# Four-layer sequence block on one core: a third accumulation step placed between the first attention scores, and its two closing additions between the first group's row maxima

## The chip, the core and the metric

The kernel runs on one core of a Trainium2 chip. The metric is device time of one launch in microseconds (us). The engines are called by the names of the profile: PE is TensorE (matrix products), PEld its weight loads, DVE VectorE, ACT ScalarE, POOL GpSimd, SP SyncE (DMA issue). Each engine works through its own instruction list in order, and the engines wait for each other through semaphores that are written out by hand in the kernel.

## The reference

The input is `x` of 4 batches, 512 tokens and 256 features, with a condition vector of 64 per batch. Four layers follow each other; the change lies in the last one and in how the kernel lays batches over each other:

```python
# layers 0 to 2: conditioned layernorm, a bottleneck with per-batch weights, a gated quantised MLP
# layer 3, per batch:
n1 = ada_rmsnorm(x, t, ...)
q, k, v = heads of n1 @ W_q.T, n1 @ W_k.T, n1 @ W_v.T      # 16 heads of 16
attn = softmax(0.25 * q k^T)                               # 512 x 512 per head
x = x + a_alpha * ((attn v) @ W_o.T)
n2 = ada_rmsnorm(x, t, ...)
x = x + f_alpha * (silu(n2 @ gate_w.T) * (n2 @ hidden_w.T) @ out_w.T + out_b)   # 1024 hidden units
```

## The kernel before, in words

The four batches run one after the other: batch 0, a hardware loop over batches 1 and 2, and batch 3. Every engine has its own function `batch(b, last, first)` with the same stages, and the order of work inside an engine is the order of the code.

**Kept blocks.** The 1024 hidden units of the closing SwiGLU are 8 blocks of 128. Batches 0 to 2 do only five of them (`NOW`) at their end; the other three (`KEPT = 3`) are done in the next batch, in its first part, where PE would otherwise wait for DVE. Batches 1, 2 and 3 each do three kept blocks of the batch before. A kept block `k` goes through `kept_gate(k)` and `kept_hidden(k)` on PE, a Silu on ACT, the product with the hidden half on DVE (`kept_product`), a high part on ACT (`kept_high`) and a low part on POOL, or on DVE for the third block (`kept_low`), and then `kept_out(k, tiles)` on PE: three products of 128x256 for each of four token tiles, twelve in all, summed in PSUM banks 6 and 7. Behind the third block `kept_output(b, h)` on DVE adds the sums of each half `h` to the result (a multiplication out of PSUM, line 927, and an addition, line 931); the second one raises `d_outs` to `b * 2`, and SP then stores the result.

**Attention.** The 16 heads are 4 groups of 4. Each group has 16 maximum tiles (`max_tile(u)` on PE, line 1374, one product of 128x512 each), whose row maxima DVE takes (`maxima(u)`, line 1031); they are turned by PE (`turn_max`, line 1419), negated by ACT and DVE into two rows (`mrow`), and copied by DMA into the operands of the scores. Then 16 score tiles follow (`score_tile`, line 1436), which ACT turns into exponentials (line 713), and after every four of them one product with the values (`weigh(g, kb)`, line 1447, four products side by side, two rows of the profile each), summed in bank 6. `max_tile(u)` writes bank `u % 3`, so it waits until DVE has taken maximum `u - 3`. The first 21 maximum tiles of a batch (`FIRST_MAX = 16 + 5`, numbers 0 to 20) stand ahead of the first score; from there scores and further maximum tiles alternate, the numbers ahead of a score being given by `max_tiles(g, k)`: 21 before score 0, 22 and 23 before score 1, 24 before score 2, 25 and 26 before score 3, 27 before score 4, 28 and 29 before score 5, 30 before score 6. `weigh(0, 0)` stands behind score 6, and tile 31 behind it.

Since the values' product starts anew in bank 6, where a kept sum lies, its first call in a batch waits for the additions:

```python
def weigh(g, kb):
    pe.wait_ge(a_p, b * (NG * T * G) + (g * T + kb + 1) * G)
    if kb == 0 and g >= 1:
        pe.wait_ge(a_o, b * (NG + 1) + g)
    if kb == 0 and g == 0 and not first:
        pe.wait_ge(d_outs, b * 2)
```

The lines around the change are `max_tile` 1374, `kept_out` 1395 (its products are recorded on line 1214), `score_tile` 1436, `weigh` 1447, `maxima` 1031, `kept_output` 922 to 932, and the two loops that set the order, from 1059 on DVE and from 1482 on PE.

Of the kernel before, what the change touches and what calls it, by code (L numbers as in the profile page):

```python
# [30 lines left out]
T = L // P  # L31
# [51 lines left out]
def build(nc, x, cond_t, cond_blk, vec_w, alpha_w, vecs, out_b, hyp_base, hyp_bias, hyp_w,  # L83
          up_w, down_w, qk_w, vo_w, gh_w, out_w, out):
    ctx = ExitStack()
    with ctx:
# [66 lines left out]
        def keys_of(g):  # L153
            return kst[(g + 2) % 3]
# [115 lines left out]
        FIRST_MAX = G * T + LEAD  # L270

        def max_tiles(g, k):

            n = G * T * g + k + 1
            return min(NU, FIRST_MAX + n + min(n, 6) // 2)
# [498 lines left out]
        def _(v):  # L777
# [62 lines left out]
            def front_stats(f, first=None):  # L840

                if first is not None:
                    v.wait_ge(first, 16)
                else:
                    v.wait_ge(x_in, f * 16)
                for t in range(T):
                    v.bn_stats(bn[:, t, :], x_tok[:, t, :]).then_inc(d_bn, 1)
                v.wait_ge(d_bn, f * T + T)
                v.sem_inc(d_held, 1)
                for t in range(T):  # L850
                    ins = v.bn_aggr(mv[:, t, :], bn[:, t, :])
                ins.then_inc(d_mv, 1)
# [69 lines left out]
            def kept_output(b, h):  # L922

                if h == 0:
                    v.wait_ge(e_kept_out, b * KEPT)
                pair = slice(2 * h, 2 * h + 2)
                v.tensor_tensor(kept_z[:, pair, :], bank[KEPT_ACC[h]].rearrange("p (t d) -> p t d", t=2),
                                alpha[:, D:2 * D].unsqueeze(1).to_broadcast([P, 2, D]), ALU.mult
                                ).then_inc(d_kept_ff, 1)
                v.wait_ge(d_kept_ff, b * 2 + h - 1)  # L930
                v.tensor_tensor(x4_tok[:, pair, :], kept_z[:, pair, :], x4_tok[:, pair, :], ALU.add
                                ).then_inc(d_outs, 1)
# [6 lines left out]
            def batch(b, last, first=False):  # L939
# [18 lines left out]
                def alphas():  # L958
                    v.wait_ge(e_alpha, b + 1)
                    v.tensor_copy(alpha[:, :], bank[7]).then_inc(d_alpha, 1)  # L960
                    v.wait_ge(d_alpha, b + 1)
                    v.tensor_tensor(alpha_ob[:, :], alpha[:, D:2 * D], outb[:, :], ALU.mult)
                    if first:
                        v.wait_ge(vow_in, 16)
                    v.tensor_tensor(wo_alpha[:, :, :], vow[:, :, D:2 * D],
                                    alpha[:, 0:D].unsqueeze(1).to_broadcast([P, C, D]), ALU.mult
                                    ).then_inc(d_woalpha, 1)
# [56 lines left out]
                def maxima(u):  # L1024

                    g, k = u // (G * T), u % (G * T)
                    v.wait_ge(e_max, b * NU + u + 1)
                    if k == 0 and g >= 2:
                        v.wait_ge(e_maxT, b * NG + g - 1)
                    col = HEAD_ORDER[k // T] * T + k % T  # L1030
                    v.reduce_max(mx[:, g % 2, col:col + 1], bank[u % RING], AX.X).then_inc(d_max, 1)  # L1031

                def maxima_lo(g):
                    v.wait_ge(a_mrow, b * NG + g + 1)
                    v.scalar_tensor_tensor(mrow[1][:, :], bank[TURN_BANK[g]][0:G * T, 0:P], -1.0, mrow[0][:, :], ALU.mult,
                                           ALU.subtract).then_inc(d_mrow, 1)
# [22 lines left out]
                def kept_low(k):  # L1059
                    v.wait_ge(a_kept_hi, b * KEPT - KEPT + k + 1)  # L1060
                    subtract(kept_hh[k % 2][:, 1, :], hh[:, k % 2, :], kept_hh[k % 2][:, 0, :], d_kept_lo)
# [3 lines left out]
                for u in range(FIRST_MAX):  # L1065
# [3 lines left out]
                    if not first:  # L1069
# [3 lines left out]
                            kept_product(2)  # L1073
                        if u == G * T + 1:
                            kept_low(2)
                if not first:
                    for h in range(2):
                        kept_output(b, h)
                u = FIRST_MAX
                for g in range(NG):  # L1080
                    for k in range(T * G):
                        while u < max_tiles(g, k):
                            maxima(u)
                            u += 1
                        if g == 1 and k == ALPHA_OUT:
                            alphas()
                        if g + 1 < NG and k == TURN_MAX[g] + 1:
                            maxima_lo(g + 1)
                        if k == TURN_HEADS and g >= 1:
                            heads_out(g - 1)  # L1090
                        if k == 4 and g == NG - 1 and not last:
                            front_stats(b + 1)
# [84 lines left out]
        def _(pe):  # L1177
# [98 lines left out]
            def batch(b, last, first=False):  # L1276
# [118 lines left out]
                def kept_out(k, tiles):  # L1395

                    if k == 0:
                        pe.wait_ge(a_v, b * 2 + 2)
                    if k < 2:
                        pe.wait_ge(p_kept_lo, b * 2 + k - 1)  # L1400
                    else:
                        pe.wait_ge(d_kept_lo, b)
                    for t in tiles:
                        ins = product(bank[KEPT_ACC[t // 2]][:, (t % 2) * D:(t % 2 + 1) * D],
                                      lambda a, c: kept_hh[k % 2][:, a, P * t:P * t + P],
                                      lambda a, c: outw[a][:, NOW + k, :], range(1),
                                      start=(k == 0 and t % 2 == 0), stop=(k == KEPT - 1), skip=True)
                    if t == T - 1:
                        ins.then_inc(e_kept_out, 1)
# [17 lines left out]
                def score_tile(g, kb, i):  # L1427

                    k = (g * T + kb) * G + i
                    if k >= RING:  # L1430
                        pe.wait_ge(a_p, b * (NG * T * G) + k - RING + 1)
                    if kb == 0 and i == 0:
                        if g == 1:
                            pe.wait_ge(keys_ones, b * 2 + 2)
                        pe.wait_ge(rows_in, b * (NG * 32) + 32 * (g + 1))
                    pe.matmul(bank[3 + k % RING], keys_of(g)[0:SROWS, i // 2, P * kb:P * kb + P],  # L1436
                              qst[g % 3][0:SROWS, i, :], start=True, stop=True).then_inc(e_score, 1)
# [46 lines left out]
                for u in range(FIRST_MAX):  # L1484
                    max_tile(u)
                    if not first:
                        if u == 2:
                            kept_gate(1)
                        if u == 4:
                            kept_hidden(1)  # L1490
                        if u == 6:
                            kept_out(0, (0, 1))
                        if u == 7:
                            kept_out(0, (2, 3))
                        if u == 8:
                            kept_gate(2)
                        if u == 10:
                            kept_hidden(2)
                        if u == 12:
                            kept_out(1, (0, 1))  # L1500
                        if u == 13:
                            kept_out(1, (2, 3))
                    if u == G * T + 1:
                        turn_max(0)
                    if u == FIRST_MAX - 1 and not first:
                        kept_out(2, range(T))
                u = FIRST_MAX
                for g in range(NG):
                    for k in range(T * G):
                        while u < max_tiles(g, k):  # L1510
                            max_tile(u)
                            u += 1
                        if g == 1 and k == AT_ALPHA:
                            alphas()
                        score_tile(g, k // G, k % G)
                        if k == 2 and g >= 1:
                            weigh(g - 1, T - 1)
                        if k % G == 2 and k > G:
                            weigh(g, k // G - 1)
                        if g + 1 < NG and k == TURN_MAX[g]:  # L1520
                            turn_max(g + 1)
                        if k == TURN_HEADS and g >= 1:
                            turn_heads(g - 1)
                        if g == NG - 1:
                            if k == 7:
                                turn_out(0)
                            if 12 <= k < 12 + T:
                                attention_out(k - 12, 0)
# [134 lines left out]
```

## Time and profile before

| | |
|---|---|
| median of 3 runs | 754.28 us (752.54 to 757.0) |
| profiled execution: its own time | 751.72 us |
| profiled execution: span of the core | 749.9 us, mean granted TensorE clock 0.930 |
| PE busy | 643.5 us (86%) |
| DVE busy | 432.8 us (58%) |
| ACT busy | 393.6 us (52%) |
| chain that ended last | PE 65%, DVE 12%, DMA 9%, ACT 8% |

The span runs from the first to the last instruction of the core; 1.8 us of the execution's own time lie around it. Busy shares are means over stages with different limits; the chain that ended last is followed back from the last instruction through whatever released each step. The granted clock is 1.00 at 2.4 GHz and 0.50 at 1.2 GHz, TensorE's two levels; values between are means over a stretch that holds both.

### The profile page before, as it was taken

The page shows a single profiled execution, that of the slowest core. Times are in us where ns is not written, and L with a number is a line of the kernel's source. Part 1 is how long each engine was busy: PE and PEld are TensorE (multiplying, and loading weights), DVE is VectorE, ACT ScalarE, POOL GpSimd, SP SyncE. Part 2 cuts the span into 40 slices and gives each one's busy share as a digit, 9 for nine tenths or more (in the row PEclk, how much of TensorE's full clock was granted, in tenths as well). Part 3 has the DMA queues.
Part 4 walks back from the last instruction along what each step waited for, and adds up shares of the span by engine and source line. Part 5 has one row for each costly group of instructions (what it writes and reads, how often), then busy time and mean ns, then how long its engine had stood idle before and what let it go on. Part 6 is the DMA issues. An engine that isn't in the chain of part 4 may idle for free.

```text
span 749.9 us, 9940 instructions
## 1 busy us (share of the span) xinstructions
PE 643.5 (86%) x3426; PEld 431.1 (57%) x3426; DVE 432.8 (58%) x860; ACT 393.6 (52%) x748; POOL 59.1 (8%) x89
## 2 busy tenths in 40 slices
PE   2855698799979989899889989799799988899896
PEld 1411577354468767544478777544478776544585
DVE  0451595688165754877165755876275747783344
ACT  1432477156773564367764474267755573368710
POOL 2010220300000002200000003100000004000000
PEclk9966699689989999899999999799999999799999
DMA  8996330521000005220000005220000004220000
GB/s 286 381 379 222 113 112 29 105 38 31 2 0 1 1 19 104 63 44 3 0 1 3 1 29 105 51 44 3 0 1 1 1 15 91 51 44 2 1 1 29
DMA packets 34483, 45.12 MB, mean 60 GB/s; under 512 B 4736, under 2 KB 27392, under 8 KB 34304
## 3 DMA queue, kind: packets, MB, share of 16 engines
q1 hardware_dynamic: 29728, 31.32, 14.9%
q0 software_dynamic: 3488, 10.49, 4.9%
q10 hardware_dynamic: 1216, 2.66, 1.4%
q8 instruction: 30, 0.49, 0.3%
q14 instruction: 21, 0.17, 0.1%
HBM read 28.45 MB, written 3.15 MB: 42 GB/s over the span
## 4 chain that ended last, share of the span: by engine, by line
PE 65%; DVE 12%; DMA 9%; ACT 8%; issue 3%; SPq 2%; ACTq 1%; DVEq 0%
PE psum L1214 31%; PE psum L1374 9%; PE psum L1447 8%; PE psum L1436 7%; DVE mx L1031 3%; DMA arena<-in_hyp_w 3%; DMA kst<-split 2%; DMA early_pieces<-in_hyp_w 2%; PE psum L1475 2%; SPq L306 1%; PE psum L1200 1%; ACT arena L713 1%; PE psum L1302 1%; PE psum L1336 1%; DMA qst<-mrow_lo 1%
## 5 line engine op out<-in xcount | busy, mean ns | idle before, releaser
L713 ACT ACTIVATE arena<-psum 128x512 f32<-128x512 f32 x256 | 141.7, 600 | 88.7 <-PE psum L1436 87.5
L1031 DVE TENSOR_REDUCE mx<-psum 128x1 f32<-128x512 f32 x256 | 162.3, 683 | 41.5 <-PE psum L1374 41.2
L1374 PE MATMUL psum<-kst,qst 96*128 96x512 f32 x192 | 87.7, 507 | 21.1 <-DMA kst<-split 10.5
L1214 PE MATMUL psum<-act,ghw_hi 128*128 128x512 f32 (+1 forms) x288 | 93.8, 390 | 3.1 <-DVE act L832 1.7
L1436 PE MATMUL psum<-qst,kst 98*128 98x512 f32 x192 | 82.2, 450 | 2.2 <-ACT arena L713 1.3
L1374 PEld LDWEIGHTS psum<-kst,qst 96*128 96x128 f32 x192 | 42.5, 224 | 60.4 <-DVE mx L1031 35.7
L1214 PE MATMUL psum<-upw_hi,kst 128*128 128x512 f32 x256 | 72.4, 404 | 1.2 <-issue 1.2
L1447 PE MATMUL psum<-arena,vals 128*17 128x512 f32 x512 | 68.8, 609 | 1.3 <-ACT arena L713 1.0
L1214 PEld LDWEIGHTS psum<-act,ghw_hi 128*128 128x128 f32 x288 | 56.0, 204 | 14.7 <-DVE act L832 3.2
L433 POOL DMA_DIRECT2D kst<-split x36 | 17.7, 497 | 492.9 <-DMA kst<-split 412.0
L1214 PE MATMUL psum<-act,ghw_lo 128*128 128x512 f32 (+1 forms) x144 | 55.0, 385 | 0.0
L1214 PEld LDWEIGHTS psum<-upw_hi,kst 128*128 128x128 f32 x256 | 47.2, 192 | 11.0 <-issue 1.3
L1436 PEld LDWEIGHTS psum<-qst,kst 98*128 98x128 f32 x192 | 38.3, 205 | 24.4 <-ACT arena L713 16.5
L617 ACT ACTIVATE arena<-psum,stat 128x512 f32<-128x512 f32 x32 | 22.0, 686 | 43.5 <-PE psum L1214 43.5
L1214 PE MATMUL psum<-upw_lo,kst 128*128 128x512 f32 x128 | 40.6, 398 | 0.0
L1043 DVE RECIPROCAL rden<-psum 128x16 f32<-128x16 f32 (+1 forms) x20 | 4.7, 233 | 60.0 <-PE psum L1459 60.0
L1117 DVE TENSOR_TENSOR arena<-arena,psum 128x512 f32<-128x512 f32 x23 | 15.8, 688 | 39.8 <-ACT arena L739 39.8
L975 DVE SCALAR_TENSOR_TENSOR arena<-psum,stat,arena 128x512 f32<-128x512 f32 x32 | 23.9, 748 | 22.9 <-ACT arena L617 22.9
L1214 PE MATMUL psum<-outw_hi,split 128*128 128x256 f32 x184 | 34.3, 284 | 1.2 <-DVE split L832 1.2
L739 ACT ACTIVATE arena<-psum 128x512 f32<-128x512 f32 x23 | 13.8, 600 | 37.5 <-PE psum L1214 37.5
L1214 PEld LDWEIGHTS psum<-act,ghw_lo 128*128 128x128 f32 x144 | 29.4, 204 | 4.3
L1214 PEld LDWEIGHTS psum<-outw_hi,split 128*128 128x128 f32 x184 | 29.5, 188 | 3.2 <-DVE split L832 1.6
(184 smaller groups left out, 1075.3 us busy)
## 6 DMA issues: line engine op xcount, KB each, us to landing
early_pieces<-in_hyp_w SPq DMA_DIRECT2D x17, 512.0 KB, 9.3
arena<-in_hyp_w SPq DMA_DIRECT2D x15, 512.0 KB, 9.2
qst<-split SPq DMA_DIRECT2D x72, 64.0 KB, 3.4
kst<-split POOLq DMA_DIRECT2D x36, 128.0 KB, 3.6
arena<-in_up_w POOLq DMA_DIRECT2D x8, 256.0 KB, 5.6
arena<-in_x SPq DMA_DIRECT2D x4, 512.0 KB, 3.8
arena<-in_gh_w POOLq DMA_DIRECT2D x8, 256.0 KB, 3.5
out_x<-arena SPq DMA_DIRECT2D x8, 256.0 KB, 2.1
```

Source lines behind the costliest of these rows:

```text
L433: pool.dma_start(keys_of(g)[32 * k:32 * k + 32, :, :].bitcast(F32), src.bitcast(F32)).then_inc(keys_in[g % 3], 16)
L617: s.activation(gl[:, n % 2, :], bank[2 * (n % 2) + 1], ACT.Gelu, scale=stat[:, RS2, t:t + 1]).then_inc(a_gelu, 1)
L713: s.activation(probs[:, kb % 2, i, :], bank[3 + n % RING], ACT.Exp).then_inc(a_p, 1)
L739: s.activation(sg[:, f % 2, :], bank[gated_bank(f, last)], ACT.Silu).then_inc(a_silu, 1)
L975: v.scalar_tensor_tensor(hbuf[:, t % 2, 512 * j:512 * j + 512], bank[2 * (n % 2)], stat[:, RS2, t:t + 1], gl[:, n % 2, :], ALU.mult, ALU.m ...
L1031: v.reduce_max(mx[:, g % 2, col:col + 1], bank[u % RING], AX.X).then_inc(d_max, 1)
L1117: v.tensor_tensor(hh[:, f % 2, :], sg[:, f % 2, :], bank[gated_bank(f, last) + 1], ALU.mult).then_inc(d_hh, 1)
L1214: ins = pe.matmul(dst, lhs(a, c), rhs(z, c), start=start and n == 0, stop=stop and n == len(terms) - 1, skip_group_check=skip)
L1374: pe.matmul(bank[u % RING], qst[g % 3][0:KROWS, i, P * t:P * t + P], keys_of(g)[0:KROWS, i // 2, :], start=True, stop=True).then_inc(e_max, 1)
L1436: pe.matmul(bank[3 + k % RING], keys_of(g)[0:SROWS, i // 2, P * kb:P * kb + P], qst[g % 3][0:SROWS, i, :], start=True, stop=True).then_inc ...
L1447: ins = pe.matmul(bank[6][32 * i:32 * i + VW, :], vals[:, kb, G * g + i, :], probs[:, kb % 2, i, :], start=(kb == 0), stop=(kb == T - 1), ...
L1475: ins = pe.matmul(bank[1 + t // 2][:, D * (t % 2):D * (t % 2) + D], oT[:, c, P * t:P * t + P], wo_alpha[:, c, :], start=(c == 0 and t % 2 ...
```

## The change

In batches 1 to 3, PE no longer does all twelve products of the third kept block behind maximum tile 20. Six stand behind score 2 and six behind score 3. DVE no longer does the two kept additions behind maximum 20; the first half stands behind maximum 27 and the second behind maximum 29. Nothing is added or left out, and the semaphores and their values are the same.

```diff
@@ DVE
-                if not first:
-                    for h in range(2):
-                        kept_output(b, h)
                 u = FIRST_MAX
                 for g in range(NG):
                     for k in range(T * G):
                         while u < max_tiles(g, k):
                             maxima(u)
                             u += 1
+                        if g == 0 and not first:
+                            if k == 4:
+                                kept_output(b, 0)
+                            if k == 5:
+                                kept_output(b, 1)
@@ PE
                     if u == G * T + 1:
                         turn_max(0)
-                    if u == FIRST_MAX - 1 and not first:
-                        kept_out(2, range(T))
                 u = FIRST_MAX
...
                         score_tile(g, k // G, k % G)
+                        if g == 0 and not first:
+                            if k == 2:
+                                kept_out(2, (0, 1))
+                            if k == 3:
+                                kept_out(2, (2, 3))
                         if k == 2 and g >= 1:
                             weigh(g - 1, T - 1)
                         if k % G == 2 and k > G:
                             weigh(g, k // G - 1)
```

PE's order of batch 3 before, from the turn of the first group's maxima: three maximum tiles (18 to 20; products of `kst` and `qst`), the twelve kept products (`kept_even`), tile 21 and score 0.

```order
L1419 MATMUL psum<-ident,mx 16x128
L1374 MATMUL psum<-kst,qst 128x512 x3
L1214 MATMUL psum<-outw_hi,kept_even 128x256 x2
L1214 MATMUL psum<-outw_lo,kept_even 128x256
L1214 MATMUL psum<-outw_hi,kept_even 128x256 x2
L1214 MATMUL psum<-outw_lo,kept_even 128x256
L1214 MATMUL psum<-outw_hi,kept_even 128x256 x2
L1214 MATMUL psum<-outw_lo,kept_even 128x256
L1214 MATMUL psum<-outw_hi,kept_even 128x256 x2
L1214 MATMUL psum<-outw_lo,kept_even 128x256
L1374 MATMUL psum<-kst,qst 128x512
L1436 MATMUL psum<-qst,kst 128x512
```

PE's order of the change at the same place (lines are two higher in its program): score 2, six kept products, tiles 25 and 26, score 3, six kept products, tile 27.

```order
L1438 MATMUL psum<-qst,kst 128x512
L1216 MATMUL psum<-outw_hi,kept_even 128x256 x2
L1216 MATMUL psum<-outw_lo,kept_even 128x256
L1216 MATMUL psum<-outw_hi,kept_even 128x256 x2
L1216 MATMUL psum<-outw_lo,kept_even 128x256
L1376 MATMUL psum<-kst,qst 128x512 x2
L1438 MATMUL psum<-qst,kst 128x512
L1216 MATMUL psum<-outw_hi,kept_even 128x256 x2
L1216 MATMUL psum<-outw_lo,kept_even 128x256
L1216 MATMUL psum<-outw_hi,kept_even 128x256 x2
L1216 MATMUL psum<-outw_lo,kept_even 128x256
L1376 MATMUL psum<-kst,qst 128x512
```

The twelve products moved from ahead of tile 21 and score 0 to between scores 2 and 4. A few rows on, the change's PE order reads tiles 28 and 29, score 5, tile 30, score 6, `weigh(0, 0)` and tile 31, as before:

```order
L1376 MATMUL psum<-kst,qst 128x512 x2
L1438 MATMUL psum<-qst,kst 128x512
L1376 MATMUL psum<-kst,qst 128x512
L1438 MATMUL psum<-qst,kst 128x512
L1449 MATMUL psum<-arena,vals 17x512 x4
L1376 MATMUL psum<-kst,qst 128x512
```

DVE's order of batch 3, as a difference (the first row is maximum 17, `kept_even` is the third block's low part, L927 and L931 the two operations of `kept_output`):

```order
 L1031 TENSOR_REDUCE mx<-psum 128x1
 L832 TENSOR_TENSOR kept_even<-arena,kept_even 128x512
-L1031 TENSOR_REDUCE mx<-psum 128x1 x3
+L1031 TENSOR_REDUCE mx<-psum 128x1 x10
 L927 TENSOR_TENSOR arena<-psum,alpha 128x512
 L931 TENSOR_TENSOR arena<-arena 128x512
+L1031 TENSOR_REDUCE mx<-psum 128x1 x2
 L927 TENSOR_TENSOR arena<-psum,alpha 128x512
 L931 TENSOR_TENSOR arena<-arena 128x512
-L1031 TENSOR_REDUCE mx<-psum 128x1 x13
+L1031 TENSOR_REDUCE mx<-psum 128x1 x4
 L1035 SCALAR_TENSOR_TENSOR mrow_lo<-psum,mrow_hi 16x128
```

Behind the low part DVE now takes ten maxima (18 to 27), the first half's pair, two maxima, the second half's pair, and the rest. ACT's and SP's orders are unchanged, and POOL's differs in line numbers only.

## Rows read from the trace of the kernel before

**Rows 1.** Timeline of batch 1: start us, us, engine, line, operation; in brackets idle, releaser.
```profile
308.20 0.56 SPq L375 DMA_DIRECT2D qst<-mrow_lo  x1
...
310.07 1.88 DVE L1031 TENSOR_REDUCE mx<-psum 128x1 f32<-128x512 f32 x3
...
312.73 0.69 DVE L927 TENSOR_TENSOR arena<-psum,alpha 128x512 f32<-128x512 f32 x1 [0.78 <-PE psum L1214]
...
315.39 6.23 DVE L1031 TENSOR_REDUCE mx<-psum 128x1 f32<-128x512 f32 x10
...
316.13 0.50 PE L1374 MATMUL psum<-kst,qst 96*128 96x512 f32 x1 [1.53 <-DVE mx L1031]
...
321.17 1.05 PE L1447 MATMUL psum<-arena,vals 128*17 128x512 f32 x8
...
322.15 0.50 PE L1374 MATMUL psum<-kst,qst 96*128 96x512 f32 x1
```

**Rows 2.** Timeline of the same places in batch 2.
```profile
475.33 1.88 DVE L1031 TENSOR_REDUCE mx<-psum 128x1 f32<-128x512 f32 x3
...
478.33 0.69 DVE L927 TENSOR_TENSOR arena<-psum,alpha 128x512 f32<-128x512 f32 x1 [1.12 <-PE psum L1214]
...
481.73 0.79 PE L1374 MATMUL psum<-kst,qst 96*128 96x512 f32 x1 [2.27 <-DVE mx L1031]
...
487.14 1.58 PE L1447 MATMUL psum<-arena,vals 128*17 128x512 f32 x8
...
488.66 0.50 PE L1374 MATMUL psum<-kst,qst 96*128 96x512 f32 x1
```

**Rows 3.** Timeline of the same places in batch 3.
```profile
638.35 1.88 DVE L1031 TENSOR_REDUCE mx<-psum 128x1 f32<-128x512 f32 x3
...
641.45 0.69 DVE L927 TENSOR_TENSOR arena<-psum,alpha 128x512 f32<-128x512 f32 x1 [1.23 <-PE psum L1214]
...
644.94 0.47 PE L1374 MATMUL psum<-kst,qst 96*128 96x512 f32 x1 [2.09 <-DVE mx L1031]
...
650.18 1.91 PE L1447 MATMUL psum<-arena,vals 128*17 128x512 f32 x8
...
652.02 0.53 PE L1374 MATMUL psum<-kst,qst 96*128 96x512 f32 x1
```

**Rows 4.** Timeline: the last values' product of batches 1 and 2 starts.
```profile
368.80 1.05 PE L1447 MATMUL psum<-arena,vals 128*17 128x512 f32 x8 [0.25 <-ACT arena L713]
...
535.33 1.05 PE L1447 MATMUL psum<-arena,vals 128*17 128x512 f32 x8 [0.25 <-ACT arena L713]
```

**Rows 5.** The chain that ended last, batch 1: start us, us, what.
```profile
310.21 2.50 PE psum L1214 x12
...
317.90 0.43 PE psum L1436
...
324.00 0.23 PE psum L1436
...
324.70 0.98 PE psum L1447 x8
```

**Rows 6.** Stretches: us, busy us and count of PE, PEld, DVE, ACT, POOL, granted clock, DMA.
```profile
306.40:310.70 4.30, 2.50 (x9) 1.25 (x10) 4.14 (x9) 0.90 (x2) 1.81 (x1) 1.00 0.02 4
310.70:314.20 3.50, 3.50 (x16) 3.11 (x14) 2.69 (x6) 0.60 (x1) 0.00 (x0) 0.51 0.57 102
314.20:317.60 3.40, 1.78 (x6) 0.76 (x5) 3.37 (x6) 1.19 (x2) 0.00 (x0) 1.00 0.51 167
317.70:321.00 3.30, 3.30 (x9) 2.15 (x7) 3.30 (x7) 1.70 (x3) 0.00 (x0) 0.50 0.00 0
...
481.50:488.20 6.70, 6.47 (x20) 3.88 (x20) 5.86 (x10) 2.98 (x5) 0.00 (x0) 0.50 0.12 42
...
645.30:652.00 6.70, 6.70 (x20) 3.24 (x18) 5.09 (x9) 2.99 (x5) 0.00 (x0) 0.50 0.10 34
```

**Rows 7.** DMA issues by operands: count, size, median us to landing.
```profile
qst<-mrow_lo SPq DMA_DIRECT2D x12, 8.0 KB, 1.8
```

## The prediction

> **What bounds the kernel now.** PE is the busiest engine and carries 65% of the chain that ended last, so I looked first for where PE waits, and read the timeline of the stretch the diff touches in each of batches 1 to 3. I count from T, the start of maximum 18 on DVE, the first one behind the third block's low part: 310.07, 475.33 and 638.35 [rows 1 to 3]. Three things are to be seen there.
>
> First, PE and DVE wait for each other once per batch. PE does the twelve kept products (2.50 us as a piece of the chain, [rows 5]); DVE has taken maximum 20 by then and waits 0.78, 1.12 and 1.23 us for them before its first kept operation, L927 [rows 1 to 3]. Then it does four operations, from 312.73 to 315.39, 2.66 us [rows 1], in which no maximum is taken, and PE, three banks ahead at most, stops before tile 24 for 1.53, 2.27 and 2.09 us [rows 1 to 3].
>
> Second, the clock. Batch 1 has PE only 2.50 of 4.30 us busy, then the granted clock is 0.51 for 3.5 us; it comes back after a stretch without a gap; PE is busy 1.78 of 3.40 us, and it is 0.50 again for 3.3 us. In batches 2 and 3 the second stretch at 1.2 GHz is 6.70 us long [rows 6]. At that level a 512-column product takes 0.43 us of the chain, at 2.4 GHz 0.23 [rows 5].
>
> Third, what follows is rigid. `weigh(0, 0)` starts at T+11.10, 11.81 and 11.83 and tile 31 at T+12.08, 13.33 and 13.67 [rows 1 to 3]. From tile 31 to the last values' product it is 46.65 us in batch 1 and 46.67 in batch 2 [rows 1, 2, 4]. So the change is worth what it does to the moment of tile 31, and to the clock just behind it.
>
> **The change part by part.**
>
> *Kept products on PE.* The same twelve products, at another place: no work is added. Ahead of tile 21 PE no longer waits for the low part; tile 21 waits for maximum 18 instead, which ends 0.68 us after T (1.88 us are two spacings of 0.6 and one duration), so it starts at T+0.73. Score 0 comes some 2 us earlier than before; the rows it needs were issued at 308.20 [rows 1] and land 1.8 us after issue [rows 7], by T, so that costs nothing.
>
> *Kept additions on DVE.* DVE's waits of 0.78 to 1.23 us go, since the products end before maximum 27 is taken. But `weigh(0, 0)` waits for `d_outs`, which now comes behind maximum 29 and all four operations. Before, it was there at 315.39, 5.78 us ahead of `weigh(0, 0)`, so this wait is new. DVE's own floor for it: a maximum every 0.617 us ((6.23 - 0.68) / 9, [rows 1]), twelve of them (18 to 29) are 7.40, with the four operations 2.66 that is T+10.06, with a release some T+10.1. This is the best case: 1.0, 1.7 and 1.7 us earlier than now.
>
> *PE may be late for it.* Maximum 27 starts at T+5.55 (nine spacings) if DVE never waits, and needs tile 27. From tile 21 to 27 PE has seven tiles, four scores and twelve kept products: 11 x 0.235 + 12 x 0.117 = 4.0 us at 2.4 GHz, 11 x 0.43 + 12 x 0.213 = 7.3 us at 1.2 GHz (kept products have half the columns, so half the price). With 0.2 us for a product's tail, tile 27 is there at T+4.9 or T+8.2: no delay, or 2.7 us and `weigh(0, 0)` at T+12.8. Batch 1 starts this stretch at 1.2 GHz (from 310.7, T+0.6) and in between lies no gap, so I let it come back after 3.5 us as it did, at T+4.1: seven tiles and scores (3.0 us) and two kept products slow, the other ten (1.17) and four tiles and scores (0.94) fast, so tile 27 is there at T+6.4, 0.9 us late: `weigh(0, 0)` at T+11.0. In batches 2 and 3 the low level began earlier against T, and the kept products that kept PE busy from T+0.15 now leave a gap of 0.7 to 0.9 us before tile 21 inside it. The one row of a long low stretch that began with a gap is that of batch 2, 6.47 of 6.70 us busy [rows 6]. So there I let it last once more as long, to T+6.1 and T+6.9. Then only about six or three kept products and tile 27 are fast: tile 27 at T+7.3 and T+7.7, `weigh(0, 0)` at T+11.9 and T+12.25. Against today: -0.1, +0.1, +0.4.
>
> *Where the stall goes.* PE's wait before tile 24 shrinks to nothing, but PE runs on through score 6 (1.0 us behind the start of maximum 27) and then stands at `weigh(0, 0)` until DVE has done a spacing, two maxima and four operations, 4.6 us behind that start. That is about 3.4 us of idle PE in one piece, longer than the 2.27 us at most of today. Behind it everything on PE is queued, tile 31 first, and DVE and ACT wait for PE's tiles.
>
> In the trace no PE product passes a waiting one: tile 24 waited for DVE up to 316.13 [rows 1] and score 2, which needs no maximum, stood behind it. The Trainium skill's page "TensorE: Matmul & The Clock Gate" (Part 3, What overlaps and what doesn't) says the same: matmuls are first in, first out, and only weight loads are pulled ahead. By that rule the 3.4 us stay idle; if products could pass, tiles 31 to 33 would fill them and the sum would lose about 0.7 us a batch.
>
> *The clock behind it.* Idle pieces of 1.5 to 2.3 us were each followed by a stretch at 1.2 GHz [rows 1 to 3, 6]; today that stretch lies over tiles that DVE's maxima pace nearly as slowly (0.617 for each). Behind `weigh(0, 0)` nothing covers it. Its price: `weigh` took 0.98 us at 2.4 GHz [rows 5] and 1.84 (652.02 - 650.18, [rows 3]) at 1.2, +0.86; the other 1.5 us of a 3.4 us stretch hold three or four products at +0.2 each, +0.7. Below: nothing, if the clock stays; above: two such stretches, 3.2 us. I take 1.4, one stretch with a little slack, since the idle is longer than those that were followed by one. Against this, batches 2 and 3 pay part of it already: their `weigh(0, 0)` took 1.52 and 1.84 us.
>
> *Sum.* The moment to compare is tile 31: `weigh` start + 0.98 + 1.4 gives T+13.4, 14.3 and 14.6, against 12.08, 13.33 and 13.67: +1.3, +1.0, +0.9, together +3.2 us. T itself doesn't move within a batch. On the profiled execution, 751.72, that is 754.9; the median of the runs shown is 2.56 us above that execution, and on it the forecast is 754.28 + 3.2 = 757.5.
>
> **Rivals.** *The low stretch doesn't fall behind the new wait, or lies elsewhere.* Then the three starts (-0.1, +0.1, +0.4) stand almost alone, and batches 2 and 3 win the 0.54 and 0.86 us that their `weigh` loses now: -1.0, 753.3. For it: where a low stretch begins differs by batch against T (from T-0.6 to T+0.6 for the first one), so some of them will miss. Against it: in all three batches an idle piece shorter than the new one sufficed. Chance 0.31.
>
> *PE keeps its pace and DVE sets the end (faster).* If PE gets 2.4 GHz by about T+2 in each batch, tile 27 is there in time, `weigh(0, 0)` starts at T+10.1 and, without a low stretch behind it, tile 31 at T+11.1: -1.0, -2.2, -2.6, together -5.8, 748.5. It decides once `weigh(0, 0)` starts by about T+10.7 in all three and the clock holds. Against it: PE's 4.3 us with 2.50 busy ahead of T [rows 6] are untouched by the change, and the first low stretch follows them. Chance 0.10.
>
> *The low level lasts twice as long behind the wait,* as 6.70 us in batches 2 and 3 [rows 6]: another 1.6 us a batch, 762. For it: the loop further on has waits of its own, as 0.25 us for ACT at the last values' product [rows 4]. Chance 0.15.
>
> *The change does nothing,* because products pass the waiting one: chance 0.01, about 753.
>
> **How the numbers follow.** The forecast (757.5; +2 to +6 around it) has 0.43. 0.5% is 3.8 us, about what a measurement of this kernel can tell from no change; the forecast of +3.2 lies just inside that bound, but what is uncertain in it reaches further up than down (the stretch can be 1.8 us dearer in each batch and 1.4 cheaper, and it is the median of runs in which it falls differently), so 0.30 of its 0.43 count as slower and 0.13 as no change. The longer low stretch is slower (0.15), the first rival is no change but for 0.02 that count as faster, the second is faster, the last no change: faster 0.12, same 0.43, slower 0.45. The range leaves out most of the faster rival and the end of the long stretch: 751.5 to 762. The forecast's own range is 755.5 to 760.
>
> **What would show it.** Right: DVE's waits before L927 are gone; PE's idle before `weigh(0, 0)` is 3 to 4 us with DVE's addition as releaser, and `weigh(0, 0)` starts at T+11 to T+12.3; the granted clock is 0.50 for 3 us or more from about then; tile 31 starts 1 us later against T than now; from tile 31 less the low stretch it is still about 46.6 us. Wrong: `weigh(0, 0)` at T+10.1 (PE was never late), a clock of 1.00 behind it, or a PE idle well under 3 us there. The sum is most easily wrong in the 1.4 us and in where the low stretches fall.

## The result and the profile after

The changed kernel takes 757.72 us (median of 18 runs, 753.63 to 761.71); the kernel before, on the same chip in between, 754.0 us (18 runs, 751.93 to 757.72). The ratio is 1.005, 95% interval 1.0029 to 1.0071: slower by 3.7 us. The profiled execution took 758.79 us, with a span of 757.0 us and a mean granted clock of 0.92.

Timeline of batch 1 in the changed kernel, at the places of [rows 1] (maximum tiles are on line 1376 there, `weigh` on 1449; T is 308.12):

```profile
308.12 4.40 DVE L1031 TENSOR_REDUCE mx<-psum 128x1 f32<-128x512 f32 x7
308.86 0.80 PE L1376 MATMUL psum<-kst,qst 96*128 96x512 f32 x1 [0.89 <-DVE mx L1031]
...
313.96 1.29 DVE L1031 TENSOR_REDUCE mx<-psum 128x1 f32<-128x512 f32 x2 [1.44 <-PE psum L1376]
...
315.81 0.69 DVE L1031 TENSOR_REDUCE mx<-psum 128x1 f32<-128x512 f32 x1 [0.56 <-PE psum L1376]
...
316.42 0.68 DVE L927 TENSOR_TENSOR arena<-psum,alpha 128x512 f32<-128x512 f32 x1
...
317.74 1.28 DVE L1031 TENSOR_REDUCE mx<-psum 128x1 f32<-128x512 f32 x2
...
319.65 0.69 DVE L931 TENSOR_TENSOR arena<-arena 128x512 f32<-128x512 f32 x1
320.26 0.68 DVE L1031 TENSOR_REDUCE mx<-psum 128x1 f32<-128x512 f32 x1
320.49 1.05 PE L1449 MATMUL psum<-arena,vals 128*17 128x512 f32 x8 [3.20 <-DVE arena L931]
321.47 0.73 PE L1376 MATMUL psum<-kst,qst 96*128 96x512 f32 x1
```

DVE no longer waits for the kept products ahead of L927, and PE no longer stops before tile 24. In their place DVE waits 1.44 and 0.56 us for tiles 25 and 27, which stand behind the products, and PE stands idle for 3.20 us ahead of `weigh(0, 0)`, released by the second half's addition. Tile 31 needed maximum 28, which DVE had taken by 318.4, and came at 321.47 all the same: nothing on PE passes the waiting product, as the Trainium skill's page "TensorE: Matmul & The Clock Gate" has it (Part 3, What overlaps and what doesn't).

The same two instructions in batches 2 and 3, where T is 474.43 and 642.77 (against [rows 2, 3]), and the start of each batch's last values' product (against [rows 4]):

```profile
487.21 1.91 PE L1449 MATMUL psum<-arena,vals 128*17 128x512 f32 x8 [3.19 <-DVE arena L931]
489.05 0.80 PE L1376 MATMUL psum<-kst,qst 96*128 96x512 f32 x1
...
655.08 1.05 PE L1449 MATMUL psum<-arena,vals 128*17 128x512 f32 x8 [3.19 <-DVE arena L931]
656.06 0.79 PE L1376 MATMUL psum<-kst,qst 96*128 96x512 f32 x1
```

```profile
369.48 1.05 PE L1449 MATMUL psum<-arena,vals 128*17 128x512 f32 x8 [0.25 <-ACT arena L713]
...
538.23 1.05 PE L1449 MATMUL psum<-arena,vals 128*17 128x512 f32 x8 [0.25 <-ACT arena L713]
...
705.28 1.05 PE L1449 MATMUL psum<-arena,vals 128*17 128x512 f32 x8 [0.25 <-ACT arena L713]
```

Stretches of the changed kernel, columns as in [rows 6]; first the low stretch that covers tiles 21 to 26 in each of the three batches, then the idle piece of batch 1 and the low stretch behind the wait in each batch:

```profile
307.95:314.70 6.75, 5.86 (x18) 4.80 (x18) 5.31 (x10) 1.79 (x3) 0.00 (x0) 0.50 0.33 60
475.20:481.90 6.70, 6.70 (x21) 5.66 (x22) 4.91 (x8) 2.39 (x4) 0.00 (x0) 0.50 0.33 59
642.50:649.20 6.70, 5.87 (x17) 4.68 (x17) 5.26 (x9) 1.79 (x3) 0.00 (x0) 0.50 0.33 59
...
317.30:320.40 3.10, 0.00 (x0) 0.00 (x0) 3.06 (x6) 0.63 (x2) 0.00 (x0) 1.00 0.24 85
321.60:324.95 3.35, 3.35 (x9) 2.26 (x9) 2.07 (x3) 1.56 (x3) 0.00 (x0) 0.50 0.18 62
...
487.20:495.60 8.40, 8.39 (x27) 3.48 (x28) 3.42 (x6) 2.54 (x5) 0.00 (x0) 0.50 0.10 33
656.10:662.85 6.75, 6.75 (x23) 3.40 (x21) 3.15 (x6) 2.54 (x5) 0.00 (x0) 0.50 0.09 30
```

The first low stretch of a batch is 6.8 us long here in each batch, from about T-0.2, T+0.7 and T-0.4 on. In the kernel before it is half as long; batch 1 stands in [rows 6], and batches 2 and 3 read:

```profile
474.70:478.00 3.30, 3.30 (x13) 2.80 (x14) 2.49 (x4) 0.00 (x0) 0.08 (x1) 0.50 0.36 64
638.50:641.80 3.30, 3.30 (x14) 3.20 (x15) 2.07 (x4) 0.00 (x0) 0.00 (x0) 0.50 0.49 86
```

That is more than one execution's chance: in every trace with the changed order of PE and no fill ahead of T (this one and e2, e3, e5, e6 and e7 below, 18 batches) the first low stretch lasts 6.8 us, in every trace with PE's order of before (the kernel before and e1, e4, e8 and e12, 15 batches) 3.4 us. What makes it longer is not shown: in batch 2 PE is busy for 6.70 of 6.70 us of it.

Against T, in us (before in brackets, from [rows 1 to 4]; batch 3's last values' product of before is the row below; the last column is from tile 31 to the last values' product, before 46.65, 46.67 and 46.39):

```profile
698.41 1.05 PE L1447 MATMUL psum<-arena,vals 128*17 128x512 f32 x8 [0.25 <-ACT arena L713]
```

| batch | `weigh(0, 0)` starts | tile 31 | last values' product | tile 31 to last |
|---|---|---|---|---|
| 1 | 12.37 (11.10) | 13.35 (12.08) | 61.36 (58.73) | 48.01 |
| 2 | 12.78 (11.81) | 14.62 (13.33) | 63.80 (60.00) | 49.18 |
| 3 | 12.31 (11.83) | 13.29 (13.67) | 62.51 (60.06) | 49.22 |

The stretch from T to the last values' product is 8.9 us longer in the two profiled executions together; their spans differ by 7.1, the medians by 3.7. A single execution of either kernel lies within some 4 us of its median, and T of batch 1, which lies ahead of all that the change touches, is anywhere between 307.86 and 310.07 us in the eleven traces without a fill ahead of it; so the parts of one trace are not to be added up to the median's difference.

### The profile page after: what moved, and what is told of

It is laid out like the page before. It is cut to its first block, busy times and chain, and to the rows that moved or that the text cites. A ratio compares the mean times of both kernels' runs of the same rounds, so it can differ in the third digit from the quotient of the medians.

```text
span 757.0 us, 9940 instructions
## 1 busy us (share of the span) xinstructions
PE 647.1 (85%) x3426; PEld 433.2 (57%) x3426; DVE 433.2 (57%) x860; ACT 394.0 (52%) x748; POOL 59.2 (8%) x89
## 4 chain that ended last, share of the span: by engine, by line
PE 65%; DVE 11%; DMA 9%; ACT 8%; issue 3%; SPq 2%; ACTq 1%; DVEq 0%
PE psum L1216 30%; PE psum L1376 10%; PE psum L1449 8%; PE psum L1438 8%; DVE mx L1031 3%; DMA arena<-in_hyp_w 3%; DMA kst<-split 2%; DMA early_pieces<-in_hyp_w 2%; PE psum L1477 2%; SPq L306 1%; PE psum L1202 1%; ACT arena L713 1%; PE psum L1304 1%; PE psum L1338 1%; ACT arena L536 1%
## 5 line engine op out<-in xcount | busy, mean ns | idle before, releaser
L1438 PE MATMUL psum<-qst,kst 98*128 98x512 f32 x192 | 84.5, 462 | 2.0 <-ACT arena L713 1.3
L1438 PEld LDWEIGHTS psum<-qst,kst 98*128 98x128 f32 x192 | 39.9, 214 | 24.5 <-ACT arena L713 16.5
L1376 PE MATMUL psum<-kst,act 96*128 96x512 f32 x64 | 30.3, 473 | 1.6 <-DVE mx L1031 1.6
```

What stands on the lines that cost most here:

```text
L1376: pe.matmul(bank[u % RING], qst[g % 3][0:KROWS, i, P * t:P * t + P], keys_of(g)[0:KROWS, i // 2, :], start=True, stop=True).then_inc(e_max, 1)
```

## The experiments

Two groups of four and a last four; T as before. All medians stand against the kernel before on the same chip, whose median was 754.18, 753.99 and 753.13 us in the three groups.

| kernel | median, us | ratio to before | interval |
|---|---|---|---|
| changed kernel | 757.72 | 1.005 | 1.0029 to 1.0071 |
| additions moved alone (e1) | 761.88 | 1.0109 | 1.0089 to 1.013 |
| the same again (e12) | 760.97 | 1.0109 | 1.0091 to 1.0126 |
| changed, additions together (e2) | 753.64 | 0.9997 | 0.9986 to 1.0009 |
| changed, wait filled (e3) | 753.98 | 1.0007 | 0.9986 to 1.0027 |
| before, wait filled (e4) | 748.92 | 0.9934 | 0.9914 to 0.9954 |
| changed, weigh later (e5) | 753.72 | 0.9993 | 0.9972 to 1.0014 |
| changed, half wait (e6) | 754.19 | 1.0 | 0.9986 to 1.0014 |
| half wait, additions together (e7) | 753.25 | 0.999 | 0.9969 to 1.0011 |
| e1, wait filled (e8) | 753.11 | 0.9981 | 0.9967 to 0.9995 |
| before, two fills (e9) | 751.2 | 0.9966 | 0.9941 to 0.9991 |
| before, early fill (e10) | 754.21 | 1.0012 | 0.9993 to 1.0032 |
| changed, two fills (e11) | 745.19 | 0.9918 | 0.9898 to 0.9938 |

A fill is a run of products of 128x512 out of resident weights, written to a bank that the next product there overwrites; it only adds work.

**One part alone (e1, and again e12).** The changed kernel with PE's order of before.

```diff
+                    if u == FIRST_MAX - 1 and not first:
+                        kept_out(2, range(T))
...
-                        if g == 0 and not first:
-                            if k == 2:
-                                kept_out(2, (0, 1))
-                            if k == 3:
-                                kept_out(2, (2, 3))
```

> The changed kernel with PE's twelve kept products put back behind tile 20; only DVE's two kept additions stay moved (behind maxima 27 and 29). T is the start of maximum 18. Theory W (the price is the new wait of weigh(0, 0) for the additions, with the idle PE and the stretch at 1.2 GHz behind it; the late products only add to it): PE is in time for tile 27, so weigh(0, 0) comes down from T+12.3 to 12.8 towards DVE's floor, T+10.1 to 10.6, but still ends a PE wait of 3 us or more with DVE's addition as releaser and a clock of 0.50 behind it; tile 31 at T+12 to 13.5, median 753 to 756. Rival P (the price is that the twelve products stand between scores 2 and 4 and make tiles 25 to 27 late): with them gone from there the whole loss goes, and what is won ahead shows: median 752 or less.

Measured: 761.88 us, outside both expectations. Its timeline, batch 1, T = 308.88:

```profile
312.02 0.69 DVE L1031 TENSOR_REDUCE mx<-psum 128x1 f32<-128x512 f32 x1 [1.27 <-PE psum L1376]
...
320.54 1.91 PE L1449 MATMUL psum<-arena,vals 128*17 128x512 f32 x8 [3.19 <-DVE arena L931]
322.38 0.80 PE L1376 MATMUL psum<-kst,qst 96*128 96x512 f32 x1
```

Rival P falls: without the products between the scores the loss doubles. Theory W had the mechanism (3.19 us idle, the same releaser) but missed DVE's wait of 1.27 us for tile 21 behind the products, so `weigh(0, 0)` came at T+11.66 and not at 10.1 to 10.6; and it had the clock's part too small. Since the profile's T to the last product was no longer than the changed kernel's (61.84, 63.00 and 62.61 us), it was run again.

> The kernel with the additions moved alone once more, for a second profile: its median was 4 us above the changed kernel though its profiled execution, at T to the last values' product, was no longer. If the place of PE's products is worth that (they keep PE computing up to T+7.5, so less falls to 1.2 GHz behind): median 761 to 762.5 again, and a profile in which tile 31 to the last product takes 49 us or more in two batches at least. If it was chance: 757 to 759.

Measured: 760.97 us, at the lower edge of what was expected, and from tile 31 to the last product 49.55, 49.08 and 49.05 us. Stretches of that run, from `weigh(0, 0)` on:

```profile
320.70:329.00 8.30, 8.30 (x27) 3.36 (x27) 3.33 (x6) 2.54 (x5) 0.00 (x0) 0.50 0.10 34
491.50:499.70 8.20, 8.20 (x27) 3.26 (x28) 3.35 (x6) 2.54 (x5) 0.00 (x0) 0.50 0.10 34
658.60:667.00 8.40, 8.40 (x27) 3.46 (x28) 3.37 (x7) 2.54 (x5) 0.00 (x0) 0.50 0.11 35
```

So the median was not chance. Here the low stretch lasts 8.2 us or more from `weigh(0, 0)` on in all three batches and takes in `weigh(0, 0)` whole, 1.84 us each time; in the changed kernel it lasted 3.4, 8.4 and 6.8 us behind the wait. But that does not account for the 3 to 4 us between e1 and the changed kernel: from T to the last product e12's three batches (63.03, 62.44 and 62.54 us) are together only 0.3 us longer than the changed kernel's, while the execution is 4.2 us longer (762.97 against 758.79). Another 3.0 us of it lie between batch 1's last product and batch 2's T, where the two orders are the same; why, no run shows.

**The wait shortened (e2).** Both additions behind maximum 27.

```diff
                             if k == 4:
                                 kept_output(b, 0)
-                            if k == 5:
                                 kept_output(b, 1)
```

> The changed kernel with both additions behind maximum 27 (maxima 28 and 29 follow them). No work changes, and PE's order is that of the changed kernel. Theory W: weigh(0, 0) is released two maxima, 1.23 us, earlier in each of three batches, T+11.1 to 11.6; the wait is still over 2 us and a stretch at 1.2 GHz still follows: 754 (-3.7 us). Rival P: tiles 25 to 27 are as late as in the changed kernel, and tile 31 is no earlier: 757.5.

Measured: 753.64 us, theory W's number, and rival P falls. `weigh(0, 0)` at T+11.21, 11.23 and 11.22 with 2.0 us of idle PE, as theory W had it; but the low stretch that it expected behind the wait followed in no batch (46.4 to 47.1 us from tile 31 to the last product). Two maxima ahead of the second addition were thus worth 4 us: some 1.1 to 1.6 us a batch in the start of `weigh(0, 0)`, and in the profiled execution the low stretch behind it as well.

**The wait filled (e3, e8, e4).**

```diff
                     if kb == 0 and g == 0 and not first:
+                        pe.wait_ge(d_outs, b * 2 - 1)
+                        keep_clock(bank[6], 9)
                         pe.wait_ge(d_outs, b * 2)
```

> The changed kernel with nine products of 512 columns, whose results are overwritten, put into bank 6 behind the first half's addition, ahead of weigh(0, 0)'s wait: the order and every wait for DVE stay, but PE computes during most of the 3.2 us. Theory W with the clock as half of the price: weigh(0, 0) starts when it did (T+12.3 to 12.8), takes 0.98 us in all three batches, the granted clock behind it is 1.00, and from tile 31 to the last values' product it is 46.7 us in place of 48.0 to 49.2: -1.4 to -2.6 us a batch, 752 to 754. Rival (the clock is no price, the lateness is all): the added products are hidden or cost a little, 757 to 759.

Measured: 753.98 us. The fill and the product in batch 1, and the stretch behind it:

```profile
318.26 2.33 PE L1297 MATMUL psum<-upw_hi 128*128 128x512 f32 x9 [0.67 <-ACT arena L713]
...
320.69 1.05 PE L1451 MATMUL psum<-arena,vals 128*17 128x512 f32 x8
```

```profile
320.70:327.50 6.80, 6.74 (x37) 3.26 (x41) 5.21 (x10) 3.96 (x9) 0.00 (x0) 1.00 0.12 41
```

`weigh(0, 0)` starts at T+12.1 to 12.5, still held by the addition, and the clock behind it is 1.00; from tile 31 on it is 46.87, 46.52 and 46.39 us. Nine added products in each of three batches take the changed kernel from 757.72 us back to the time of the kernel before: its loss is the clock behind the wait, for the wait itself ends about as late as it did. On e1 the same fill was put:

> The kernel with the additions moved alone (761.9) and the same nine overwritten products ahead of weigh(0, 0)'s wait. It came out 4 us above the changed kernel although weigh(0, 0) started 0.6 to 1.1 us earlier against T. If its loss is the clock (theory W, the wait leaves PE idle for 3.2 us): weigh(0, 0) at T+11.7, 0.98 us long, tile 31 at T+12.7, 46.7 us from there on: 752 to 754, a gain of 8 to 10 us from added work. If it lies elsewhere: 760 or more.

Measured: 753.11 us, `weigh(0, 0)` at T+11.63 to 11.67, tile 31 at T+12.61 to 12.65: 8.8 us won with added work, and `weigh(0, 0)` no earlier than in e1, so e1's loss is the clock behind its wait. In the kernel before, six such products behind score 1:

```diff
                         score_tile(g, k // G, k % G)
+                        if g == 0 and k == 1 and not first:
+                            keep_clock(bank[5], 6)
```

> The kernel before with six such products put into bank 5 behind score 1, so that PE computes during its wait for maximum 21 (1.5 to 2.3 us). If the clock is a price there too: no stretch at 1.2 GHz from T+7 on, PE goes at DVE's pace, weigh(0, 0) starts at about T+10.2 in place of 11.1 to 11.8 and takes 0.98 us in all batches: -0.9 to -2.5 us a batch, about 749. If that low stretch is hidden under DVE's maxima: no change, 754.

Measured: 748.92 us. Batch 1 (T = 307.86), and the stretch from there:

```profile
310.96 0.69 DVE L927 TENSOR_TENSOR arena<-psum,alpha 128x512 f32<-128x512 f32 x1 [1.23 <-PE psum L1214]
...
312.01 1.54 PE L1295 MATMUL psum<-upw_hi 128*128 128x512 f32 x6
...
314.36 0.50 PE L1374 MATMUL psum<-kst,qst 96*128 96x512 f32 x1 [0.81 <-DVE mx L1031]
...
318.61 1.05 PE L1447 MATMUL psum<-arena,vals 128*17 128x512 f32 x8
```

```profile
312.70:322.70 10.00, 8.93 (x41) 3.94 (x39) 9.13 (x16) 5.23 (x11) 0.00 (x0) 1.00 0.15 52
```

The low stretch of before that I took as nearly covered by DVE's maxima was not: without it `weigh(0, 0)` starts at T+10.75 in all three batches in place of 11.1 to 11.8. It is not the expected T+10.2, since the first low stretch stays and DVE still waits for the kept products ahead of L927 (1.23 us here).

**The wait moved (e5, e6, e7).** e5 puts `weigh(0, 0)` behind score 8:

```diff
-                        if k % G == 2 and k > G:
+                        if k % G == 2 and k > G and (first or (g, k) != (0, 6)):
                             weigh(g, k // G - 1)
+                        if (g, k) == (0, 8) and not first:
+                            weigh(0, 0)
```

> The changed kernel with weigh(0, 0) of batches 1 to 3 behind score 8 in place of score 6, so that tiles 31 and 32 and scores 7 and 8 stand ahead of the wait. Theory W (the price is PE's idle piece at that wait and the clock behind it): about 0.9 us of the 3.2 are used by those four products, so tile 33 and all behind it come 0.9 us earlier a batch; the idle piece is still over 2 us and a stretch at 1.2 GHz follows: 755. If the wait itself cost nothing: 757.7.

Measured: 753.72 us; the wait falls into two pieces, one at tile 31 for maximum 28 behind the first addition and one at `weigh`, and no low stretch followed. Batch 1 (T = 309.45):

```profile
320.11 0.50 PE L1376 MATMUL psum<-kst,qst 96*128 96x512 f32 x1 [1.20 <-DVE mx L1031]
...
322.13 1.05 PE L1449 MATMUL psum<-arena,vals 128*17 128x512 f32 x8 [0.68 <-DVE arena L931]
```

e6 lets it wait only for the half that reads its bank:

```diff
-                        pe.wait_ge(d_outs, b * 2)
+                        pe.wait_ge(d_outs, b * 2 - 1)
...
 def turn_max(g):
+                    if g == 1 and not first:
+                        pe.wait_ge(d_outs, b * 2)
```

> The changed kernel with weigh(0, 0) waiting for the first half's addition only (it alone reads bank 6); the wait for the second half, which reads bank 7, stands ahead of the turn of the second group's maxima, the next writer of bank 7. No work changes. Theory W: weigh(0, 0) starts at T+9.8 in place of 12.3 to 12.8, with under 1 us of idle PE ahead of it, and tile 31 at T+10.8; PE waits about 1.3 us further on, at tile 33, for maximum 30 behind the second half's addition. Median 747 to 751. Rival R (DVE's operations up to maximum 30 set the time, wherever PE waits): no more than the additions standing together gave, 753.

Measured: 754.19 us, rival R's number. Batch 1, T = 308.82:

```profile
318.94 1.05 PE L1451 MATMUL psum<-arena,vals 128*17 128x512 f32 x8 [0.67 <-ACT arena L713]
...
322.57 0.28 PE L1423 MATMUL psum<-ident,mx 128*16 128x128 f32 x1 [1.46 <-DVE mx L1031]
```

`weigh(0, 0)` starts at T+10.12 and tile 31 at T+11.11, 2.2 us ahead of the changed kernel, but the turn of the second group's maxima waits 1.46 us for maximum 31, behind the second addition; batch 1 even has a low stretch behind that. In batches 2 and 3, which have none, tile 31 is as early (T+10.75 and 10.94), but from it to the last product it is 47.97 and 47.72 us: part of what an earlier tile 31 wins is waited away behind it, so what follows is less rigid than the prediction took it to be. With both additions together (e7):

> As the kernel whose weigh(0, 0) waits for the first half only, and both additions behind maximum 27. weigh(0, 0) at T+9.8 again; the wait is now at tile 31, for maximum 28 behind both additions: tile 31 at about T+11.8, everything from maximum 30 on as early as in the other. Theory W: 748 to 751, whichever of the two orders; an idle piece of about 1 us and little or no stretch at 1.2 GHz. Rival R: 753.

Measured: 753.25 us, `weigh(0, 0)` at T+9.9 to 10.0, tile 31 at T+11.7 to 11.8: rival R's number again. In these traces a low stretch followed the idle piece of 3.2 us every time (the changed kernel, e1, e12), the shorter pieces of e2, e5 and e7 never and those of e6 in one batch of three; what DVE has to do up to maximum 31 is the same wherever PE waits. All six kernels in which no low stretch, or one at most, follows the wait but the first one stays (e2, e3, e5 to e8) lie between 753.1 and 754.2.

**The first low stretch (e9, e10, e11).** Four products ahead of tile 20:

```diff
                 for u in range(FIRST_MAX):
+                    if u == FIRST_MAX - 1 and not first:
+                        pe.wait_ge(a_kept_silu, b * KEPT)
+                        keep_clock(bank[3], 4)
                     max_tile(u)
```

> The kernel before with the four products ahead of tile 20 alone. If the first stretch at 1.2 GHz goes and has a price of its own: 0.8 us a batch off DVE's wait, but the later idle piece of 2 us before tile 24 and the second stretch stay: 751 to 752.5. If not: 754.

Measured: 754.21 us. The profiled execution took 749.06 us, 5 us less and the fastest of ten, so its trace doesn't stand for the median. In it the first low stretch is gone in all three batches, DVE no longer waits ahead of L927, and `weigh(0, 0)` starts at T+10.31, 10.61 and 10.60 in place of 11.10, 11.81 and 11.83. The second low stretch stays, as expected, and is as long as in the kernel before (3.4, 6.8 and 6.8 us, from T+6 to T+7 on), in batches 2 and 3 over `weigh(0, 0)`. So this execution bears the expectation out and the median doesn't; why the other executions are slower is not shown. From T in batch 1 (308.39), and the second low stretch of batch 2 (T = 473.06):

```profile
308.40:314.40 6.00, 3.60 (x20) 2.73 (x20) 5.93 (x11) 1.20 (x2) 0.00 (x0) 1.00 0.55 129
478.80:485.20 6.40, 6.40 (x20) 3.25 (x18) 5.07 (x9) 2.98 (x5) 0.00 (x0) 0.51 0.11 40
```

> The kernel before with the six overwritten products behind score 1 (748.9 alone) and four more, in bank 3, ahead of tile 20, where PE waits 1.04 us for maximum 17. If the first stretch at 1.2 GHz also has a price: it begins later or not at all, the twelve kept products take 1.4 us in place of 2.5, DVE's wait of 0.8 to 1.2 us before its additions goes, weigh(0, 0) starts at T+10.0 in place of 10.75: 746 to 747. If that stretch is hidden, or lasts all the same: 748.9.

Measured: 751.2 us, with a wide spread (744.43 to 753.91), and not the expected 746 to 747. One fill more than in e4 won nothing more; whether it is worse is not settled, since the two intervals overlap. The profiled execution, 746.17 us, is again 5 us faster than the median: in it batches 1 and 3 had a clock of 1.00 throughout, with `weigh(0, 0)` at T+9.5, and batch 2 a low stretch of 6.8 us from T+7.3 on.

> The changed kernel with PE computing overwritten products in both of its idle places, four ahead of tile 20 and three behind it, and nine ahead of weigh(0, 0)'s wait. This tries the rival of the prediction in which PE keeps its pace: with a clock of 1.00 from T on, tile 27 is in time, DVE never waits (1.44 and 0.5 us in the changed kernel), weigh(0, 0) starts at DVE's floor, T+10.1 to 10.4, tile 31 at T+11.1 to 11.4 and no stretch at 1.2 GHz follows: 749 to 750 (the one fill alone gave 754.0). If late tiles have another cause than the clock: 753 to 754.

Measured: 745.19 us, the fastest of all. Batch 1 (T = 309.32), and its stretches:

```profile
309.01 0.86 PE L1297 MATMUL psum<-upw_hi 128*128 128x512 f32 x3
309.32 6.36 DVE L1031 TENSOR_REDUCE mx<-psum 128x1 f32<-128x512 f32 x10
...
319.57 1.05 PE L1451 MATMUL psum<-arena,vals 128*17 128x512 f32 x8
...
320.56 0.50 PE L1376 MATMUL psum<-kst,qst 96*128 96x512 f32 x1
```

```profile
309.30:319.50 10.20, 9.20 (x41) 6.06 (x39) 10.01 (x18) 4.16 (x7) 0.00 (x0) 1.00 0.29 65
319.60:326.40 6.80, 6.73 (x37) 3.24 (x41) 5.22 (x10) 3.99 (x9) 0.00 (x0) 1.00 0.12 41
```

DVE takes its ten maxima without a wait (6.36 us for the ten, 6.23 in [rows 1]), `weigh(0, 0)` starts at T+10.25, 10.27 and 10.32, and the granted clock is 1.00 in all three batches from T to T+22. Against e9, the order of before with its two idle places filled, it is faster beyond the intervals; against e4 the intervals overlap.

## Why the prediction was right, and where its terms were off

The time (757.5 forecast, 757.72 measured) and the mechanism hold; two of the sizes don't, and that the total came out is in part luck.

- *The new wait.* "PE ... stands at `weigh(0, 0)` until DVE has done a spacing, two maxima and four operations ... about 3.4 us of idle PE": 3.20, 3.19 and 3.19 us, with the addition as releaser. Shortening it (e2), filling it (e3) or moving it (e5, e6) each took the loss against the kernel before away whole, to within the interval. Since the filled wait ends about as late (e3) or just as late (e8) as the idle one, what is lost is the clock behind it, as the sum had it, and not the lateness.
- *PE late for tile 27.* Forecast `weigh(0, 0)` at T+11.0, 11.9 and 12.25; measured 12.37, 12.78 and 12.31. In batch 1 the step that failed is "I let it come back after 3.5 us as it did, at T+4.1": the low stretch lasted 6.8 us, to T+6.6. The reason given, that no gap lies in between, doesn't carry: in batch 2 PE was busy without a gap from tile 21 on (6.70 of 6.70 us) and the clock stayed low all the same. That the clock is the cause of the lateness is shown by e11: at 1.00 from T on, `weigh(0, 0)` is at DVE's floor, T+10.1 by the prediction's sum, 10.25 to 10.32 measured.
- *The clock behind the wait.* The term was 1.4 us a batch, "one stretch with a little slack". In the profiled execution tile 31 to the last product is 1.4, 2.5 and 2.6 us longer than 46.65, and `weigh(0, 0)` of batch 2 pays 0.86 besides: the rival of the long stretch was there in two batches. Filled (e3), 46.4 to 46.9 us came back.
- *Why the sum still came out.* The two profiled executions differ by 8.9 us in the stretch, the medians by 3.7 us, forecast 3.2. In the traces the sum is thus nearly three times the forecast: `weigh(0, 0)` started 2.7 us later than before in the three batches together (forecast 0.4), and the clock behind it cost more than 1.4 us in two of them. That the medians differ by so much less is luck as far as the forecast goes: executions of one kernel differ by several us, and how often the low stretches fall where was not measured.
- *The rival "PE keeps its pace".* Its mechanism is real but was barred by the low stretch around T, as argued: with that and the wait filled, the changed order (e11, 745.19) is faster than the kernel before, and than the order of before with its two places filled (e9, 751.2).
- *What I had wrong about before.* "Today that stretch lies over tiles that DVE's maxima pace nearly as slowly" undervalued it: e4 wins 5 us there.

What stays open: why the first low stretch is twice as long with the changed order of PE; why the medians of e9 and e10 lie 5 us above their profiled executions; and where e1 loses 3 to 4 us more than the changed kernel, since their traces don't differ by that between T and the last product. e8 shows only that without the low stretch behind the wait e1's loss is gone.

## What to carry to other kernels

When an operation is moved later on one engine, look for the first instruction elsewhere that waits for its end, and for what is queued behind that: here twelve products and four additions changed place without changing size, and the price was one semaphore wait of 3.2 us on the busiest engine, by way of the stretch at 1.2 GHz that followed it. Such a stretch over work that nothing covers can decide between two orders, so compare them by the granted clock behind each wait as well as by the idle time. Before tuning such an order, fill the waits with overwritten products: it tells what the clock costs, and here it was worth more than any reordering (0.9934 on the kernel before, 0.9918 on the changed one). Judge it by the median of several executions: the profiled ones of e9 and e10 were 5 us faster than their medians.

## What the runs showed that was not expected

- Added work made kernels faster: nine products a batch took 8.8 us off e1 (761.88 to 753.11) and 3.7 us off the changed kernel, six took 5 us off the kernel before.
- The same idle piece of 3.2 us was followed by low stretches of 3.4, 6.8 and 8.4 us in one execution, and of 8.2 us or more from `weigh(0, 0)` on in each batch of e12, with PE busy all through them (8.40 of 8.40 us).
- Idle pieces of 2.0 us (e2) were followed by none, those of 1.53 to 2.27 us in the kernel before [rows 1 to 3] by stretches of 3.3 and 6.7 us.
- A fill can remove a low stretch in the trace and leave the median where it was (e10: no first low stretch in the profiled execution, 749.06 us, but a median of 754.21).
